# Two-part float16 products in a fused graph and attention kernel: terms with the high part first, the low part behind its own wait

## The chip, the cores and the metric

The kernel runs on one core of a Trainium2 chip. The metric is the device time of one execution in microseconds (us), the median of several runs.

## What is computed

The input x is 128 images of 128 tokens by 512 features, float32; adj is a 0/1 matrix of 128 by 128 for each image. Two layers follow one another, each with a residual sum and a layer norm:

```
x = layernorm(x + L0(x, adj))     # L0: one head, no scaling
x = layernorm(x + L1(x, adj))     # L1: 16 heads of 32, biases, output projection

L0: output = f @ weight; q = f @ wq; k = f @ wk
    alpha = max(q @ k.T, 0) * (adj != 0); alpha = softmax(alpha, axis=rows)
    return alpha @ output
L1: q, k, v = x @ Wq + bq, x @ Wk + bk, x @ Wv + bv, by heads
    scores = where(adj == 0, -inf, q @ k.T / sqrt(32)); attn = softmax(scores)
    return (attn @ v) @ Wo + bo
```

## The kernel before

**Groups.** The 128 images go in 32 groups of four (512 tokens). Each engine runs a fixed list of steps, written out by hand: `PE_ORDER` (TensorE), `ACT_ORDER` (ScalarE), `DVE_ORDER` (VectorE), `POOL_ORDER` (GpSimd) and `SP_ORDER` (SyncE, which issues all DMAs). An entry is (step, number, age); with age 1 the step belongs to the group before, with age 2 to the one before that. So while the first layer of group g is worked on, the second layer of g-1 and the end of g-2 run between its steps. `schedule` (L117) rolls the list out over the groups, and the engines meet only through semaphores.

**Split products.** To keep nearly float32 precision, each operand is held as two float16 parts, HI and LO. A product is three matmuls, HI with HI, HI with LO and LO with HI, summed in PSUM (`split_product`, L410 to L414; all of its matmuls show as L413). ScalarE rounds a PSUM result to the HI part (L581 for most, semaphore `f_hi`; L656 for oT, semaphore `ohi_ready`), then VectorE makes the LO part from the same PSUM bank and the HI part (helper `lo_part`, L665; it raises `f_free` for the projections, `o_ready` for oT, `p0_ready` for p0).

**The steps of TensorE** (`step`, from L440), for one group:
- `t` 0 to 3 (L457): W_A by xT, where W_A is wq times wk transposed; its parts go to bT.
- `alpha` 0, 1 (L466): scores of two images each, xT by bT, in 128-column matmuls. Before the first it waits at L468 until the LO part of the last t is made.
- `z` 0 to 3 (L478): x times the softmax p0, four images of 128 columns in one bank. Before the first it waits at L480 for p0, both parts, of all images. Its parts go to bT as well.
- `g` 0 to 3 (L486): bT by W_0, one image each. It waits at L488 for the LO part of z 3.
- `v`, `q`, `k` (L494 to L513): projections of the first layer's normed output yT. v k waits for image k's yT; q 0 waits for the yT of all four images.
- `S`, `PV`: attention scores and attention times values.
- `fin` 0 to 3 (L541): oT by W_O, one image each. It waits at L542 for both parts of oT.

Order of TensorE around the change, from `PE_ORDER`: ... S 1, t 2, t 3, fin 2 (group before last), alpha 0, alpha 1, v 1, v 2, z 0 to z 3, PV 12 to 15, S 2, g 0, g 1, fin 3, g 2, g 3, v 3, PV 0 to 3, S 3, fin 0, v 0, q 0, k 0, ...

**From g to yT.** After g k, VectorE adds the residual and takes the moments (L779, L782, L784), GpSimd makes scale and shift (L842 to L847), ScalarE norms (L611) and rounds to y_p (L622), GpSimd makes the LO part (L851), and SyncE issues the transposing DMA to yT (L393). In ScalarE's list o 0 (the HI part of oT of image 0) stands between the y_parts of images 2 and the norm0 of image 3.

**Banks.** PSUM has seven ring banks for the projections and scores, given out in the order of TensorE's steps (`ring_free`, L442 to L449), and one bank for PV.

The lines that decide here are:

```
468:  pe.wait_ge(f_free, freed(g, "t", KT - 1))            # alpha, k == 0
480:  pe.wait_ge(p0_ready, image(g, sizes[g]))             # z, k == 0
488:  pe.wait_ge(f_free, freed(g, "z", KT - 1))            # g, k == 0
498:  pe.wait_ge(yT_turned[b], 16 * (g + 1))               # q and k, k == 0, for every image b
542:  pe.wait_ge(o_ready, image(g, k + 1))                 # fin
```

Of the kernel before, what the change touches and what calls it, by code (L numbers as in the profile page):

```python
# [12 lines left out]
P = 128  # L13
# [5 lines left out]
KT = 4  # L19
# [17 lines left out]
OT_BUFS = 2  # L37
# [54 lines left out]
]  # L92

FRONT_JOBS = ("t", "alpha", "z", "g", "q", "k", "v", "fin")
HI_JOBS = ("t", "z", "q", "k", "v")
# [18 lines left out]
    return True  # L114


def schedule(order, sizes):  # L117
    ages = [age for _, _, age in order]
    return [(what, k, p - age) for p in range(min(ages), len(sizes) + max(ages)) for what, k, age in order
            if 0 <= p - age < len(sizes) and taken(what, k, sizes[p - age])]  # L120


def numbered(steps, jobs):
# [3 lines left out]
def graph_layers(nc, x, adj, w0, wq0, wk0, wq, bq, wk, bk, wv, bv, wo, bo, out):  # L127
    images = x.shape[0]
    sizes = group_sizes(images)
    first = [sum(sizes[:g]) for g in range(len(sizes))]  # L130
    pe_steps, act_steps, dve_steps, pool_steps, sp_steps = (
        schedule(order, sizes) for order in (PE_ORDER, ACT_ORDER, DVE_ORDER, POOL_ORDER, SP_ORDER))
    job_at = numbered(pe_steps, FRONT_JOBS)
    hi_at = numbered(act_steps, HI_JOBS)
    freed_at = numbered(dve_steps, FRONT_JOBS)
# [12 lines left out]
    def image(g, k):  # L148
        return first[g] + k
# [11 lines left out]
    with ExitStack() as ctx:  # L161
# [145 lines left out]
        def freed(g, *job):  # L307

            return freed_at[(*job, g)] + 1
# [97 lines left out]

        @block.tensor
        def _(pe):
            def split_product(bank, left, right, k, of, last_inc=None):  # L410

                for n, (a, b) in enumerate([(HI, HI), (HI, LO), (LO, HI)]):
                    mm = pe.matmul(bank, left(a), right(b), start=(k == 0 and n == 0), stop=(k == of - 1 and n == 2))  # L413
                return mm  # L414


            pe.wait_ge(consts_ready, 1)
# [22 lines left out]
            def step(what, k, g):  # L440
                def ring_free(turns):

                    for turn in range(turn_of[what, k, g], turn_of[what, k, g] + turns):
                        if turn >= RING:
                            held, n, of = holders[turn - RING]
                            if held == "sm":
                                pe.wait_ge(sm_ready, softmax(of, n + 1))
                            else:
                                pe.wait_ge(f_free, freed(of, held, n))  # L449

                def bank_for():
                    ring_free(1)
                    return front_bank(g, what, k)

                toks = sizes[g] * P

                if what == "t":  # L457
                    if k == 0:
                        pe.wait_ge(xT_turned, 16 * image(g, sizes[g]))
                    bank = bank_for()  # L460
                    for t in range(KT):
                        if g == 0 and k == 0:
                            pe.wait_ge(wa_split, t + 1)
                        mm = split_product(bank[:, 0:toks], lambda p: W_A[:, p, t, k * P:(k + 1) * P], lambda p: xT[:, 0:sizes[g], p, t, :], t, KT)
                    mm.then_inc(f_full, 1)
                elif what == "alpha":  # L466
                    if k == 0:
                        pe.wait_ge(f_free, freed(g, "t", KT - 1))  # L468
                    bank = bank_for()
                    for n in range(2):  # L470
                        b = 2 * k + n
                        tok = slice(b * P, (b + 1) * P)
                        for t in range(KT):
                            mm = split_product(bank[:, n * P:(n + 1) * P], lambda p: xT[:, b, p, t, :], lambda p: bT[:, p, t, tok], t, KT)
                    mm.then_inc(f_full, 1)
                    if g == 0 and 2 * k + 2 == sizes[0]:
                        bias_product()
                elif what == "z":  # L478
                    if k == 0:
                        pe.wait_ge(p0_ready, image(g, sizes[g]))  # L480
                        pe.wait_ge(xlo_ready, image(g, sizes[g]))
                    bank = bank_for()
                    for n in range(sizes[g]):
                        mm = split_product(bank[:, n * P:(n + 1) * P], lambda p: x_p[:, n, p, k * P:(k + 1) * P], lambda p: p0[:, p, n, :], 0, 1)
                    mm.then_inc(f_full, 1)
                elif what == "g":  # L486
                    if k == 0:
                        pe.wait_ge(f_free, freed(g, "z", KT - 1))  # L488
                        if g == 0:
                            pe.wait_ge(w_split, W0_READY)  # L490
                    bank = bank_for()
                    for t in range(KT):
                        mm = split_product(bank[:, :], lambda p: bT[:, p, t, k * P:(k + 1) * P], lambda p: W_0[:, p, t, :], t, KT)
                    mm.then_inc(f_full, 1)  # L494
                elif what in ("q", "k"):
                    if k == 0:
                        for b in range(sizes[g]):
                            pe.wait_ge(yT_turned[b], 16 * (g + 1))
                        if g == 0:
                            pe.wait_ge(w_split, WQ_READY if what == "q" else WK_READY)  # L500
                    bank = bank_for()
                    w = W_Q if what == "q" else W_K
                    for t in range(KT):
                        mm = split_product(bank[:, 0:toks], lambda p: w[:, p, t, k * P:(k + 1) * P], lambda p: yT[:, 0:sizes[g], p, t, :], t, KT)
                    mm.then_inc(f_full, 1)
                elif what == "v":
                    pe.wait_ge(yT_turned[k], 16 * (g + 1))
                    if g == 0:
                        pe.wait_ge(w_split, WV_READY)
                    bank = bank_for()  # L510
                    for t in range(KT):
                        mm = split_product(bank[:, :], lambda p: yT[:, k, p, t, :], lambda p: W_V[:, p, t, :], t, KT)
                    mm.then_inc(f_full, 1)  # L513
                elif what == "S":
                    if k == 0:
                        for projected in ("q", "k"):
                            pe.wait_ge(f_free, freed(g, projected, KT - 1))
                    ring_free(QUADS)
                    tok = slice(k * P, (k + 1) * P)
                    for t in range(KT):  # L520
                        for n, (a, b) in enumerate([(HI, HI), (HI, LO), (LO, HI)]):
                            for r in range(4):
                                rows = slice(r * DH, (r + 1) * DH)
                                mm = pe.matmul(s_bank(g, k, r)[:, t * P:(t + 1) * P], qk[rows, 0, a, t, tok],  # L524
                                               qk[rows, 1, b, t, tok], start=(n == 0), stop=(n == 2))
                    mm.then_inc(s_full, 1)
                elif what == "PV":
                    n, quad = divmod(k, QUADS)
                    if quad == 0:
                        pe.wait_ge(f_free, freed(g, "v", n))  # L530
                        wait(pe, o_ready, image(g, n))
                        if image(g, n) == 0:
                            pe.wait_ge(bo_added, 1)
                    pe.wait_ge(pT_turned[softmax(g, k) % PT_BUFS], 16 * (softmax(g, k) // PT_BUFS + 1))
                    for m, (a, b) in enumerate([(HI, HI), (HI, LO), (LO, HI)]):
                        for h in range(4):
                            cols = slice((4 * h + quad) * DH, (4 * h + quad + 1) * DH)
                            mm = pe.matmul(pv_bank[h * DH:(h + 1) * DH, quad * P:(quad + 1) * P], v_p[:, a, n, cols],  # L538
                                           pT[:, softmax(g, k) % PT_BUFS, b, h, :], start=(m == 0), stop=(m == 2))
                    mm.then_inc(pv_done, 1)  # L540
                elif what == "fin":  # L541
                    pe.wait_ge(o_ready, image(g, k + 1))  # L542
                    if g == 0:
                        pe.wait_ge(w_split, WO_READY)
                    bank = bank_for()
                    for t in range(KT):
                        mm = split_product(bank[:, :], lambda p: oT[:, k % OT_BUFS, p, t, :], lambda p: W_O[:, p, t, :], t, KT)
                    mm.then_inc(f_full, 1)

            run_steps(pe_steps, step)  # L550
# [343 lines left out]
```

## Time and profile before

| | |
|---|---|
| median of 3 runs | 2512.26 us (2509.77 to 2512.34) |
| the profiled execution's own time | 2509.52 us |
| its span | 2507.7 us |
| TensorE (PE) busy | 97% of the span |
| VectorE, ScalarE, GpSimd busy | 83%, 78%, 51% |
| DMA, hardware queue 1 | 59.0% of the 16 DMA engines' time |
| mean granted clock of TensorE | 0.995 |

The span is the profiled part of the execution; 1.8 us lie around it. In rows of the trace a number in square brackets is the idle time of the engine just before that row, with what ended it. "issue" means that nothing which the profile shows ended it. Starts are us from the span's start. A matmul's shown duration runs past the start of the next one, since they are pipelined; the distance between starts is what one costs.

### The profile page before, as it was taken

To read this page: it belongs to the slowest core of one execution; us is meant where nothing else is said; L and a number is where in the kernel's file an instruction comes from. 1 tells how busy PE (TensorE), PEld (TensorE's weight loads), DVE (VectorE), ACT (ScalarE), POOL (GpSimd) and SP (SyncE) were. 2 spreads that over 40 slices of the span, in tenths; PEclk is the share of its full clock that TensorE was granted. 3 is DMA by queue.
4 is the path that set the end of the run, shared out by engine and by line. 5 is a ranking of instruction groups with operands and counts; after the bars stand their busy time and mean duration, and the time that the engine had idled before them with its cause. 6 is when DMAs were issued, how large, how long until landed. Compare 5 with 4: busy or idle time off the path is not lost.

```text
span 2507.7 us, 70006 instructions
## 1 busy us (share of the span) xinstructions
PE 2421.3 (97%) x24648; PEld 1247.3 (50%) x24648; DVE 2093.6 (83%) x7508; ACT 1959.3 (78%) x6286; POOL 1267.1 (51%) x1800
## 2 busy tenths in 40 slices
PE   8899999999999999999999999999999999999996
PEld 4444555544555545555445555445555445554452
DVE  5688888888888888888888888888888888888887
ACT  4578777878877888778787778788778787787877
POOL 0255554455554455554555544554544555545555
PEclk9999999999999999999999999999999999999998
DMA  6266655566665566555666556655556665665646
GB/s 175 63 115 119 129 113 110 116 125 119 119 121 100 113 132 123 107 119 112 117 124 125 113 111 113 127 119 121 115 107 112 134 119 106 120 113 116 130 89 119
DMA packets 888046, 293.22 MB, mean 117 GB/s; under 512 B 834832, under 2 KB 851216, under 8 KB 887696
## 3 DMA queue, kind: packets, MB, share of 16 engines
q1 hardware_dynamic: 887696, 288.75, 59.0%
q8 instruction: 196, 3.21, 0.6%
q14 instruction: 154, 1.26, 0.2%
HBM read 49.55 MB, written 33.55 MB: 33 GB/s over the span
## 4 chain that ended last, share of the span: by engine, by line
PE 64%; DVE 9%; POOL 9%; ACT 7%; issue 5%; DMA 5%; SPq 1%; ACTq 0%; POOLq 0%; DVEq 0%
PE ring L413 59%; ACT e L639 3%; POOL y_p L851 3%; PE pv_bank L538 3%; DVE sm L800 3%; DMA yT<-y_p 2%; DMA pT<-p_p 2%; PE ring L524 2%; POOL ln L845 2%; DVE ln L782 2%; DVE y_sb L779 2%; POOL yb L867 1%; ACT p_p L649 1%; ACT y_sb L611 1%; POOL ln L847 1%
## 5 line engine op out<-in xcount | busy, mean ns | idle before, releaser
L855 POOL TENSOR_TENSOR e<-e,einv 128x512 f32<-128x512 f32 x512 | 585.1, 1153 | 968.4 <-DVE einv L811 968.0
L639 ACT ACTIVATE e<-sm,nmax 128x128 f32<-128x128 f32 x2048 | 789.9, 388 | 7.8 <-DVE nmax L800 7.8
L800 DVE CUSTOM_DVE_ANT_0 sm<-ring,maskb 128x128 f32<-128x128 f32 x2048 | 460.7, 281 | 35.3 <-PE ring L524 35.2
L665 DVE SCALAR_TENSOR_TENSOR p_p<-e,p_p 128x512 f16<-128x512 f32 x512 | 445.8, 876 | 48.9 <-ACT p_p L649 44.8
L649 ACT ACTIVATE p_p<-e 128x512 f16<-128x512 f32 x512 | 314.2, 621 | 184.0 <-DMA pT<-p_p 141.3
L413 PE MATMUL ring<-W_O,oT 128*128 128x512 f16 x1536 | 357.0, 383 | 36.4 <-DVE oT L665 35.8
L639 ACT ACTIVATION_READ_ACCUMULATOR e<-sm,nmax 128x1 f32 x2048 | 386.1, 189 | 0.0
L413 PE MATMUL ring<-yT,W_Q 128*128 128x512 f16 x1536 | 347.4, 379 | 12.2 <-DMA yT<-y_p 10.9
L413 PE MATMUL ring<-W_V,yT 128*128 128x512 f16 x1536 | 348.9, 380 | 4.6 <-DMA yT<-y_p 4.6
L413 PE MATMUL ring<-xT,W_A 128*128 128x512 f16 x1536 | 347.5, 379 | 0.3 <-DMA xT<-x_p 0.3
L413 PE MATMUL ring<-W,bT 128*128 128x512 f16 x1536 | 342.0, 379 | 2.0 <-DVE bT L665 2.0
L413 PE MATMUL ring<-yT,W_K 128*128 128x512 f16 x1536 | 341.9, 379 | 0.0
L413 PEld LDWEIGHTS ring<-W_O,oT 128*128 128x128 f16 x1536 | 148.1, 98 | 218.3 <-DVE oT L665 42.1
L413 PEld LDWEIGHTS ring<-yT,W_Q 128*128 128x128 f16 x1536 | 145.7, 98 | 196.2 <-issue 25.7
L413 PEld LDWEIGHTS ring<-yT,W_K 128*128 128x128 f16 x1536 | 149.1, 98 | 184.0 <-issue 7.5
L413 PEld LDWEIGHTS ring<-W_V,yT 128*128 128x128 f16 x1536 | 149.1, 98 | 180.4 <-DMA yT<-y_p 5.5
L413 PEld LDWEIGHTS ring<-W,bT 128*128 128x128 f16 x1536 | 147.7, 98 | 179.2 <-DVE bT L665 2.4
L413 PEld LDWEIGHTS ring<-xT,W_A 128*128 128x128 f16 x1536 | 144.8, 98 | 174.6 <-DMA xT<-x_p 2.2
L611 ACT ACTIVATE y_sb<-y_sb,ln 128x512 f32<-128x512 f32 x128 | 104.1, 814 | 154.2 <-POOL ln L847 154.1
L788 DVE SCALAR_TENSOR_TENSOR qk<-ring,bqk,qk 128x512 f16<-128x512 f32 x256 | 181.5, 743 | 37.9 <-ACT qk L583 37.6
L867 POOL TENSOR_TENSOR yb<-y_sb,bo_all 128x512 f32<-128x512 f32 x128 | 178.4, 1394 | 52.4 <-DVE z_sb L820 52.4
L581 ACT ACTIVATE bT<-ring 128x512 f16<-128x512 f32 x256 | 151.3, 591 | 56.1 <-PE ring L413 46.7
(84 smaller groups left out, 3335.1 us busy)
## 6 DMA issues: line engine op xcount, KB each, us to landing
x_sb<-in_x SPq DMA_DIRECT2D x128, 256.0 KB, 2.7
out_x<-z_sb SPq DMA_DIRECT2D x128, 256.0 KB, 2.9
adj_i<-in_adj SPq DMA_DIRECT2D x32, 256.0 KB, 2.9
pT<-p_p SPq DMA_TRANSPOSE x512, 3.3
xT<-x_p SPq DMA_TRANSPOSE x128, 2.9
yT<-y_p SPq DMA_TRANSPOSE x128, 2.9
y_sb<-in_L_gnn_wq SPq DMA_DIRECT2D x1, 1024.0 KB, 5.5
yb<-in_L_gnn_wk SPq DMA_DIRECT2D x1, 1024.0 KB, 7.9
```

The costliest lines, as they stand in the source:

```text
L413: mm = pe.matmul(bank, left(a), right(b), start=(k == 0 and n == 0), stop=(k == of - 1 and n == 2))
L538: mm = pe.matmul(pv_bank[h * DH:(h + 1) * DH, quad * P:(quad + 1) * P], v_p[:, a, n, cols], pT[:, softmax(g, k) % PT_BUFS, b, h, :], start ...
L581: i = act.activation(dst, src, ACT.Copy, scale=scale)
L611: act.activation(y_sb[:, k, :], y_sb[:, k, :], ACT.Identity, bias=ln0[:, k, 10:11], scale=ln0[:, k, 9:10]).then_inc(y_ready, 1)
L639: act.activation(e1[:, softmax(g, k) % E_BUFS, h, :], sm[:, softmax(g, k) % SM_BUFS, h, :], ACT.Exp, scale=-1.0, bias=nmax[:, softmax(g, k ...
L649: act.activation(p_p[:, softmax(g, k) % P_BUFS, HI, :], e1[:, softmax(g, k) % E_BUFS, :, :].rearrange("p h m -> p (h m)"), ACT.Copy, scale ...
L665: return dve.scalar_tensor_tensor(out=dst, in0=src, scalar=scale, in1=hi, op0=ALU.mult, op1=ALU.subtract)
L788: dve.scalar_tensor_tensor(out=qk[:, n, LO, k, 0:toks], in0=front_bank(g, what, k)[:, 0:toks], scalar=bqk[:, n, k:k + 1], in1=qk[:, n, HI, ...
L800: last = dve.tensor_tensor_reduce(out=sm[:, softmax(g, k) % SM_BUFS, h, :], in0=s_bank(g, n, quad)[:, h * P:(h + 1) * P], in1=maskb[:, n, ...
L851: pool.tensor_tensor(y_p[:, k, LO, :], y_sb[:, k, :], y_p[:, k, HI, :], ALU.subtract).then_inc(ylo_ready, 1)
L855: pool.tensor_tensor(e1[:, n, :, :], e1[:, n, :, :], einv[:, n, :].unsqueeze(2).to_broadcast([P, 4, P]), ALU.mult).then_inc(e_normed, 1)
L867: pool.tensor_tensor(yb[:, k, :], y_sb[:, k, :], bo_all[:, :], ALU.add).then_inc(yb_ready, 1)
```

## The change

`split_product` stays for t, z, q, k and v. For alpha, g and fin two helpers take its place: `high_terms` issues the two terms that need only the HI part of the newly made operand, `low_term` the third. In alpha the new operand is the right one (bT), in g (bT) and fin (oT) the left one. The matmuls are the same in number and shape, in another order, with these waits:

- alpha 0 waits for the HI part of t 3, runs the high terms of its first image (8 matmuls), and only then waits for the LO part of t 3.
- z 0 waits for xlo as before, and for p0 image by image.
- g 0 runs its high terms, tile by tile, behind the HI part of z t, then its low terms, tile by tile, behind the LO part of z t. g 1 to 3 have the new order of terms (8 high, 4 low) without waits.
- fin k waits for the HI part of oT, runs 8 high terms, then waits for the LO part and runs 4 low terms.

`schedule` also takes a list of steps for the end, which is empty for every engine, so the steps and their order stay as they were.

```diff
+PE_TAIL = ""
...
-def schedule(order, sizes):
+def schedule(order, tail, sizes):
     ages = [age for _, _, age in order]
-    return [(what, k, p - age) for p in range(min(ages), len(sizes) + max(ages)) for what, k, age in order
-            if 0 <= p - age < len(sizes) and taken(what, k, sizes[p - age])]
+    last = []
+    for row in tail.split():
...
+    steady = [(what, k, p - age) for p in range(min(ages), len(sizes) + max(ages)) for what, k, age in order
+                if 0 <= p - age < len(sizes) and taken(what, k, sizes[p - age])]
+    return [step for step in steady if step not in ending] + last
...
+            BOTH_READY, NEW_LEFT, NEW_RIGHT = (
+                ((HI, HI), (HI, LO), (LO, HI)), ((HI, HI), (HI, LO), (LO, HI)), ((HI, HI), (LO, HI), (HI, LO)))
...
+            def high_terms(bank, left, right, k, of, terms):
+
+                for n, (a, b) in enumerate(terms[:2]):
+                    pe.matmul(bank, left(a), right(b), start=(k == 0 and n == 0), stop=False)
+
+            def low_term(bank, left, right, k, of, terms):
+
+                a, b = terms[2]
+                return pe.matmul(bank, left(a), right(b), start=False, stop=(k == of - 1))
...
                 elif what == "alpha":
                     if k == 0:
-                        pe.wait_ge(f_free, freed(g, "t", KT - 1))
+                        pe.wait_ge(f_hi, his_done(g, "t", KT - 1))
                     bank = bank_for()
-                    for n in range(2):
+
+                    def scores(part, n):
                         b = 2 * k + n
                         tok = slice(b * P, (b + 1) * P)
                         for t in range(KT):
-                            mm = split_product(bank[:, n * P:(n + 1) * P], lambda p: xT[:, b, p, t, :], lambda p: bT[:, p, t, tok], t, KT)
+                            mm = part(bank[:, n * P:(n + 1) * P], lambda p: xT[:, b, p, t, :], lambda p: bT[:, p, t, tok], t, KT, NEW_RIGHT)
+                        return mm
+
+                    for n in range(2):
+                        scores(high_terms, n)
+                        if k == 0 and n == 0:
+                            pe.wait_ge(f_free, freed(g, "t", KT - 1))
+                        mm = scores(low_term, n)
                     mm.then_inc(f_full, 1)
...
                 elif what == "z":
+                    bank = bank_for()
                     if k == 0:
-                        pe.wait_ge(p0_ready, image(g, sizes[g]))
                         pe.wait_ge(xlo_ready, image(g, sizes[g]))
-                    bank = bank_for()
                     for n in range(sizes[g]):
+                        if k == 0:
+                            pe.wait_ge(p0_ready, image(g, n + 1))
...
                 elif what == "g":
-                    if k == 0:
-                        pe.wait_ge(f_free, freed(g, "z", KT - 1))
-                        if g == 0:
-                            pe.wait_ge(w_split, W0_READY)
+                    if k == 0 and g == 0:
+                        pe.wait_ge(w_split, W0_READY)
                     bank = bank_for()
...
                     for t in range(KT):
-                        mm = split_product(bank[:, :], lambda p: bT[:, p, t, k * P:(k + 1) * P], lambda p: W_0[:, p, t, :], t, KT)
+                        if k == 0:
+                            pe.wait_ge(f_hi, his_done(g, "z", t))
+                        dense(high_terms, t)
+                    for t in range(KT):
+                        if k == 0:
+                            pe.wait_ge(f_free, freed(g, "z", t))
+                        mm = dense(low_term, t)
...
                 elif what == "fin":
-                    pe.wait_ge(o_ready, image(g, k + 1))
+                    pe.wait_ge(ohi_ready, image(g, k + 1))
...
                     for t in range(KT):
-                        mm = split_product(bank[:, :], lambda p: oT[:, k % OT_BUFS, p, t, :], lambda p: W_O[:, p, t, :], t, KT)
+                        dense(high_terms, t)
+                    pe.wait_ge(o_ready, image(g, k + 1))
+                    for t in range(KT):
+                        mm = dense(low_term, t)
                     mm.then_inc(f_full, 1)
```

## Rows read from the trace of the kernel before

**Rows 1.** The page, busy us of each engine, share of the span.
```profile
PE 2421.3 (97%) x24648; PEld 1247.3 (50%) x24648; DVE 2093.6 (83%) x7508; ACT 1959.3 (78%) x6286; POOL 1267.1 (51%) x1800
```

**Rows 2.** TensorE's waits, 75 to 2420 us: total us, times, longest.
```profile
PE ring L413 <- DVE oT L665: 27.2, 31, 1.1
PE ring L413 <- DMA yT<-y_p: 10.7, 20, 1.6
PE ring L413 <- DVE p L665: 2.2, 3, 1.0
...
PE ring L413 <- issue: 1.3, 7, 0.2
```

**Rows 3.** Timeline of TensorE, one group: fin 0 and q 0.
```profile
1046.87 2.76 PE L413 MATMUL ring<-W_O,oT 128*128 128x512 f16 x12 [0.88 <-DVE oT L665]
...
1052.85 2.75 PE L413 MATMUL ring<-yT,W_Q 128*128 128x512 f16 x12 [0.62 <-DMA yT<-y_p]
```

**Rows 4.** Timeline of the same group, ScalarE and VectorE on oT.
```profile
1045.51 0.58 ACT L656 ACTIVATE oT<-pv_bank 128x512 f16<-128x512 f32 x1
...
1046.12 0.69 DVE L665 SCALAR_TENSOR_TENSOR oT<-pv_bank,oT 128x512 f16<-128x512 f32 x1 [2.11 <-ACT oT L656]
```

**Rows 5.** The chain of waits, 1020 to 1130 us: start us, us, what.
```profile
1027.21 0.81 PE pv_bank L538 x48
...
1052.60 0.25 issue
...
1103.26 0.81 PE pv_bank L538 x48
```

**Rows 6.** Instructions on yT, 967 to 978 us: ns min/median/max, first and last start.
```profile
L413 PE MATMUL ring<-yT,W_Q x7: 377/379/379, 976.7 to 978.0; 128*128 128x512 f16 x7
L393 SPq DMA_TRANSPOSE yT<-y_p x4: 1231/1236/1310, 968.8 to 973.7; - x4
...
DMA to landing us min/median/max: 2.7/3.4/4.3
```

**Rows 7.** Instructions on yT, 660 to 673 us.
```profile
L413 PE MATMUL ring<-yT,W_Q x9: 379/379/379, 671.1 to 672.9; 128*128 128x512 f16 x9
L393 SPq DMA_TRANSPOSE yT<-y_p x4: 1231/1240/1314, 663.0 to 667.9; - x4
...
DMA to landing us min/median/max: 2.7/2.9/3.6
```

**Rows 8.** Timeline of TensorE at the start, alpha and g of group 0, alpha of 1.
```profile
40.20 4.48 PE L413 MATMUL ring<-bT,xT 128*128 128x128 f16 x48 [3.25 <-DVE bT L665]
...
52.64 10.53 PE L413 MATMUL ring<-W,bT 128*128 128x512 f16 x48 [1.42 <-DVE bT L665]
...
106.66 2.85 PE L413 MATMUL ring<-bT,xT 128*128 128x128 f16 x48 [1.42 <-DVE bT L665]
```

**Rows 9.** Timeline of ScalarE at the start, HI part of t 3 of group 0.
```profile
36.99 0.60 ACT L581 ACTIVATE bT<-ring 128x512 f16<-128x512 f32 x1 [0.19 <-PE ring L413]
```

**Rows 10.** Timeline of TensorE, alpha 0, 1 and z 0 to 3 of a middle group.
```profile
1016.51 2.84 PE L413 MATMUL ring<-bT,xT 128*128 128x128 f16 x48
...
1024.37 2.84 PE L413 MATMUL ring<-p,x_p 128*128 128x128 f16 x48
```

**Rows 11.** Stretches: busy PE, PEld, DVE, ACT, POOL, then granted clock, DMA share, GB/s.
```profile
40.20:44.50 4.30, 4.30 (x48) 4.30 (x49) 1.81 (x8) 0.65 (x3) 0.00 (x0) 0.60 0.00 0
...
100.00:2400.00 2300.00, 2254.78 (x23227) 1164.84 (x23226) 1958.39 (x7087) 1835.86 (x5931) 1193.52 (x1680) 1.00 0.60 116
```

**Rows 12.** Timeline around 796 us, VectorE's low parts of p0 and TensorE's z.
```profile
795.61 1.24 DVE L665 SCALAR_TENSOR_TENSOR p<-e,st,p 128x128 f16<-128x128 f32 x4
...
796.91 2.85 PE L413 MATMUL ring<-p,x_p 128*128 128x128 f16 x48 [0.98 <-DVE p L665]
```

**Rows 13.** The chain of waits, last fin: start us, us, what.
```profile
2497.10 0.61 ACT oT L656
...
2498.48 2.78 PE ring L413 x12
```

More of the change, by code:

```diff
@@ L92 @@
 ]
+PE_TAIL = ""
+ACT_TAIL = ""
+DVE_TAIL = ""
+POOL_TAIL = ""
+SP_TAIL = ""
 FRONT_JOBS = ("t", "alpha", "z", "g", "q", "k", "v", "fin")
@@ L114, in taken @@
     return True
-def schedule(order, sizes):
+def schedule(order, tail, sizes):
     ages = [age for _, _, age in order]
-    return [(what, k, p - age) for p in range(min(ages), len(sizes) + max(ages)) for what, k, age in order
-            if 0 <= p - age < len(sizes) and taken(what, k, sizes[p - age])]
+    last = []
+    for row in tail.split():
+        what, k, back = row.split(".")
+        last.append((what, int(k), len(sizes) - 1 - int(back)))
+    ending = set(last)
+    steady = [(what, k, p - age) for p in range(min(ages), len(sizes) + max(ages)) for what, k, age in order
+                if 0 <= p - age < len(sizes) and taken(what, k, sizes[p - age])]
+    return [step for step in steady if step not in ending] + last
 def numbered(steps, jobs):
@@ L131, in graph_layers @@
     pe_steps, act_steps, dve_steps, pool_steps, sp_steps = (
-        schedule(order, sizes) for order in (PE_ORDER, ACT_ORDER, DVE_ORDER, POOL_ORDER, SP_ORDER))
+        schedule(order, tail, sizes) for order, tail in (
+            (PE_ORDER, PE_TAIL), (ACT_ORDER, ACT_TAIL), (DVE_ORDER, DVE_TAIL), (POOL_ORDER, POOL_TAIL), (SP_ORDER, SP_TAIL)))
     job_at = numbered(pe_steps, FRONT_JOBS)
@@ L409, in _, with split_product @@
         def _(pe):
-            def split_product(bank, left, right, k, of, last_inc=None):
-                for n, (a, b) in enumerate([(HI, HI), (HI, LO), (LO, HI)]):
+            BOTH_READY, NEW_LEFT, NEW_RIGHT = (
+                ((HI, HI), (HI, LO), (LO, HI)), ((HI, HI), (HI, LO), (LO, HI)), ((HI, HI), (LO, HI), (HI, LO)))
+            def split_product(bank, left, right, k, of):
+                for n, (a, b) in enumerate(BOTH_READY):
                     mm = pe.matmul(bank, left(a), right(b), start=(k == 0 and n == 0), stop=(k == of - 1 and n == 2))
                 return mm
+            def high_terms(bank, left, right, k, of, terms):
[4 more added lines that the diff above has]
+                return pe.matmul(bank, left(a), right(b), start=False, stop=(k == of - 1))
             pe.wait_ge(consts_ready, 1)
@@ L486, in step, with dense @@
                 elif what == "g":
-                    if k == 0:
-                        pe.wait_ge(f_free, freed(g, "z", KT - 1))
-                        if g == 0:
-                            pe.wait_ge(w_split, W0_READY)
+                    if k == 0 and g == 0:
+                        pe.wait_ge(w_split, W0_READY)
                     bank = bank_for()
+                    def dense(part, t):
+                        return part(bank[:, :], lambda p: bT[:, p, t, k * P:(k + 1) * P], lambda p: W_0[:, p, t, :], t, KT, NEW_LEFT)
                     for t in range(KT):
-                        mm = split_product(bank[:, :], lambda p: bT[:, p, t, k * P:(k + 1) * P], lambda p: W_0[:, p, t, :], t, KT)
+                        if k == 0:
[5 more added lines that the diff above has]
+                        mm = dense(low_term, t)
                     mm.then_inc(f_full, 1)
@@ L545, in step, with dense @@
                     bank = bank_for()
+                    def dense(part, t):
+                        return part(bank[:, :], lambda p: oT[:, k % OT_BUFS, p, t, :], lambda p: W_O[:, p, t, :], t, KT, NEW_LEFT)
                     for t in range(KT):
-                        mm = split_product(bank[:, :], lambda p: oT[:, k % OT_BUFS, p, t, :], lambda p: W_O[:, p, t, :], t, KT)
+                        dense(high_terms, t)
+                    pe.wait_ge(o_ready, image(g, k + 1))
+                    for t in range(KT):
+                        mm = dense(low_term, t)
                     mm.then_inc(f_full, 1)
```

## The prediction
> **What bounds the kernel now.** I read the page's busy shares first: TensorE is busy 2421 us, 97% of the span, and VectorE, next to it, 83% [rows 1]. TensorE is close to full, so only its 86 us of idle time (2507.7 less 2421.3) can be won, and the second view, its waits, says whose they are [rows 2]. Between 75 and 2420 us it waits 31 times for the LO part of oT, once a group, 27.2 us in all. It waits 20 times for the yT DMA (10.7 us) and 7 times with no releaser named (1.3 us). The timeline of one group [rows 3] shows both: fin 0 starts 0.88 us late, at 1046.87; then v 0; then q 0 starts 0.62 us late at 1052.85. The oT rows give fin 0's wait from inside: ScalarE makes the HI part from 1045.51 to 1046.09, VectorE the LO part from 1046.12 to 1046.81 [rows 4]. With fin behind the HI part it could start 0.72 us earlier (0.69 for the operation and 0.03 ahead of it; TensorE is free from 1046.87 less 0.88, 1045.99).
>
> The third view decides what that is worth. The chain of waits does not pass through this fin: it leaves TensorE at the end of PV 15 (1027.21 + 0.81 = 1028.02), goes through ScalarE, VectorE (the scores, then g's residual and moments), GpSimd and the last yT DMA, which lands at 1052.60, and comes back to TensorE 0.25 us later, at q 0 [rows 5]. From q 0 TensorE runs on to the end of the next PV 15, 1104.07. So a group's period is a loop of 24.8 us outside TensorE and 51.2 us on it, and fin 0 lies in the part that runs beside the 24.8.
>
> Does this hold in the other groups? In the one before, the idle time of q 0 is one of the seven that are put down to "issue". The last yT DMA is issued at 973.7 and the quickest of the four takes 2.7 us, so it lands near 976.4 [rows 6]; with 0.25 us on top that is the 976.7 at which q 0 starts. I count these seven as yT waits too: 27 of the 30 q 0 in the stretch are released by yT. The other three are like the one at 671.1, where the last DMA was issued at 667.9 and landed near 670.6 [rows 7]: there TensorE itself was last, by some 0.2 to 0.3 us (671.1 less 670.6 and 0.25).
>
> **The change part by part.** The number of matmuls and weight loads is the same.
>
> *fin 0, steady groups.* It starts 0.72 us earlier 31 times, 22 us in all. In the 27 groups in which yT releases q 0, v 0 or q 0 then waits 0.72 us longer, and nothing is left: 0. What is late next is named: the last yT DMA. Its own path is not touched, since ScalarE's o 0, VectorE's o 0 and g 3 start when they did. In the three others the gain is their slack, about 0.25 each: **0.8 us** (bounds 0 and 2.2, three times 0.72). fin 1 to 3 have no wait in steady groups: 0.
>
> *alpha and g, steady groups.* No wait of theirs is in the stretch beyond the first 120 us, so there is nothing to remove: 0. In the reordered products the last matmul of a step ends where it did.
>
> *alpha 0 of group 0.* It waits 3.25 us for the LO part of t 3, until 40.20 [rows 8], though the HI part was there at 37.59 [rows 9]. Eight of its 48 matmuls move ahead. At full clock 48 take a shown 2.84 us [rows 10]; here they took 4.48, since the granted clock averaged 0.60 from 40.20 to 44.50, that is partly the lower level of 1.2 GHz [rows 11]. Eight matmuls are worth 0.45 us at 2.4 GHz (8 of 48 of about 2.7) and 0.9 at 1.2 GHz. I take **0.9**, as the clock fell after the idle time that mostly stays. If it does not fall, 4.48 less 2.84 comes on top of 0.45: 2.1. Bounds 0.45 and 2.1.
>
> *g 0 of group 0.* It waits 1.42 us for the LO part of z 3 [rows 8]. The eight high matmuls last 8 x 0.216 = 1.73 us (0.216: 10.53 less the last one's 0.38, by 47), longer than the wait, so the wait goes whole: **1.4** (bounds 0.7, if the HI parts come one by one, and 1.4). This step leads straight to the first yT DMA, so it is on the path.
>
> *alpha 0 of group 1.* Idle 1.42 [rows 8]: the LO part follows the HI part by one VectorE operation of 0.69, and eight 128-column matmuls fill 0.45 of that: **0.45** (0 to 0.7). g 0 of group 1 also loses a wait of 0.63, but the chain goes on from z, not from there: 0, at most 0.6.
>
> *z image by image.* Three times TensorE waits for the p0 of image 3 (2.2 us in all [rows 2]); one is at 796.91, idle 0.98, with four LO parts made in 1.24 us, one every 0.31 [rows 12]. Started at image 0, each image's three matmuls (0.17 us) run in the gaps, and the step ends 0.17 us after the last part and not 0.67: 0.5 each, and this is on the chain, ahead of PV 15. **1.5** (0 to 2.2).
>
> *The last fin.* oT's HI part is there at 2497.71, fin starts at 2498.48 and ends the kernel's chain [rows 13]: 2497.71 + 0.05 against 2498.48, **0.7** (0.6 to 0.8). The other late fins of the end stand beside exp and pT work that sets the time there: 0.
>
> *The new waits.* About 14 more semaphore waits in a group. If they are satisfied I take 0: in a middle group z's 48 matmuls take 2.84 us, the same as alpha's 48 [rows 10], though z asks for four banks and alpha for two. On the TensorE part of the loop lie only four of them (alpha's and z's, since g comes after PV 15). Upper bound 0.06 us each, the delay from the end of oT's LO part to fin 0 [rows 3, 4]: 4 x 0.06 x 31, 7 us lost.
>
> **Sum:** 0.8 + 0.9 + 1.4 + 0.45 + 1.5 + 0.7 = 5.8 us. The profiled execution took 2509.5 (its span of 2507.7 and 1.8 around it, which stay), so 2503.7 by it; it was the fastest of what was measured, 2.7 below the median of 2512.3, which would become **2506.5**. A measurement of this kernel can tell about 0.2 %, 5.0 us, from no change. With the bounds (2 to 9 us gained, not all at one end) and the spread of the runs, this case's own range is 2502 to 2511.
>
> **The rule that speaks against it.** What the row shows: with 0.88 us and up to 1.6 us of idle time in every group, the granted clock was 1.00 over 2300 us, with 45 us of idle in it [rows 11]. The change gathers the short waits into one longer ahead of q 0, 0.9 to 1.4 us in most groups and 2.3 in one (its 1.6 and 0.7). The Trainium skill, page "TensorE: Matmul & The Clock Gate", section "A second HAM failure mode: psum-queue depth-cycling", says that frequent short idles of TensorE between bursts of matmuls make its clock swing between the two levels. By it the steady groups should already run at times at 1.2 GHz; the trace does not agree for idles of these lengths, and the sum stays as it is.
>
> **Rivals.**
> 1. *The fin waits are won in full.* The last yT DMA comes earlier too, or q 0 was bound by TensorE. For it: seven q 0 are not put down to the DMA, and their idle of about 0.2 us is little [rows 2]. Against: the landing 0.25 us ahead of q 0 [rows 5, 6]. Time: 27 groups more by 0.72, 20 us more: 2487. Chance 0.12.
> 2. *The gain of the start is taken back.* The loop of the first groups is closed by a path of ScalarE or the DMAs that does not start from these steps; only the last fin and a part of z stay, 1 to 2 us: about 2511. Chance 0.15.
> 3. *Slower: the clock falls at the gathered wait.* Its place is q 0, with k 0 to k 2 behind it. The 3.25 us of idle time at the start were followed by the lower level [rows 8, 11]; the gathered waits come nearer to that. One fall costs about 1.6 us (4.48 less 2.84), on the chain, since q 0 to PV 15 is on it. In all 30 groups: 48 less 6, 42 us slower, 2554. It is slower by over 0.2 % from 7 groups on (7 x 1.6 less 5.8 is over 5.0). Against it: the longest wait of the steady part, 1.6 us, was followed by no fall [rows 2, 11]. Chance 0.07, the price of satisfied waits at its upper bound with it.
>
> That the change does nothing where it is placed is, for alpha and g of steady groups, part of the forecast.
>
> **How the numbers follow.** Forecast 0.66, rivals 0.12, 0.15, 0.07. The forecast's 5.8 lies just over the 5.0 us that can be told: two thirds of it count as faster, 0.43, and with rival 1 this makes 0.55. The rest of it and rival 2 are within 0.2 %: 0.38. Slower 0.07. The range reaches above to rival 2 with the runs' spread, 2513, and below to a part of rival 1, 2498; the ends of rivals 1 and 3 stay out, together under 2 in 10.
>
> **What would show it.** TensorE's waits for oT in the steady stretch fall from 27 us to about 5, at 0.16 each, and those for yT rise from 10.7 by about 20, now also at v 0. The distance from one q 0 to the next stays near 76 us (24.8 and 51.2). The last yT DMA still lands 0.25 us ahead of q 0. At the start g 0 follows z without idle time, and alpha 0 of group 1 comes some 2.3 us before 106.66. Wrong it would be if that distance shrinks by 0.7 (rival 1), if the waits for yT do not rise, or if the granted clock drops in the middle (rival 3).

## The result and the profile after

The changed kernel takes 2505.06 us (median of 15 runs, 2501.55 to 2507.24), the kernel before in the same rounds 2511.04 us (15 runs, 2507.46 to 2512.89). The ratio is 0.9978, 95% interval 0.9972 to 0.9985: 6.0 us by the medians, 3.8 to 7.0 by the interval, against 5.8 forecast.

The two profiled executions differ by less, 2507.24 against 2509.52 us, spans of 2505.4 and 2507.7. The one of after is the slowest of its 15 runs, the one of before faster than its median. So the traces show where time is won and lost, and the size of the whole comes from the medians.

TensorE's waits from 75 to 2420 us, which answer to [rows 2] (total us, times, longest):

```profile
PE ring L428 <- DMA yT<-y_p: 30.4, 32, 2.1
PE ring L434 <- ACT oT L705: 6.1, 28, 1.1
...
PE ring L434 <- ACT bT L630: 0.7, 1, 0.7
```

L434 is a high term, L439 a low term, L428 a product that was not split up. The waits for oT fell from 27.2 to 6.1 us and those for yT rose from 10.7 to 30.4: of 21.1 us taken away at fin, 19.7 came back at yT. (The prediction counted the seven waits named "issue", 1.3 us, as yT waits. There are none now, so by its count 18.4 us came back.) The waits for p0, 2.2 us, are gone. The timeline of the group of [rows 3], TensorE and then ScalarE's HI part:

```profile
1045.98 1.90 PE L434 MATMUL ring<-W_O,oT 128*128 128x512 f16 x8 [0.17 <-ACT oT L705]
1047.72 1.03 PE L439 MATMUL ring<-W_O,oT 128*128 128x512 f16 x4
1048.86 2.76 PE L428 MATMUL ring<-W_V,yT 128*128 128x512 f16 x12
1052.64 1.67 PE L428 MATMUL ring<-yT,W_Q 128*128 128x512 f16 x7 [1.02 <-DMA yT<-y_p]
```

```profile
1045.35 0.58 ACT L705 ACTIVATE oT<-pv_bank 128x512 f16<-128x512 f32 x1
```

fin 0 starts 0.05 us after the HI part and waits 0.17 instead of 0.88; q 0 waits 1.02 instead of 0.62. v 0 also starts some 0.3 us later than it could: fin 0's twelve matmuls cost 2.6 us, which would put it at 1048.57 and not at 1048.86. The chain of waits, to be laid beside [rows 5]:

```profile
1027.04 0.81 PE pv_bank L580 x48
...
1052.39 0.24 issue
...
1103.05 0.81 PE pv_bank L580 x48
```

From the end of PV 15 (1027.85) to q 0 (1052.64) it is still 24.8 us, and 51.2 us from there to the next end of PV 15. The distance from q 0 of group 1 to q 0 of group 31 measures this over all groups; first the kernel before, then after:

```profile
140.35 2.75 PE L413 MATMUL ring<-yT,W_Q 128*128 128x512 f16 x12 [0.37 <-DMA yT<-y_p]
...
2422.36 2.75 PE L413 MATMUL ring<-yT,W_Q 128*128 128x512 f16 x12 [0.25 <-DMA yT<-y_p]
```

```profile
139.54 2.75 PE L428 MATMUL ring<-yT,W_Q 128*128 128x512 f16 x12 [1.66 <-DMA yT<-y_p]
...
2420.58 2.75 PE L428 MATMUL ring<-yT,W_Q 128*128 128x512 f16 x12 [0.98 <-DMA yT<-y_p]
```

30 groups took 2282.0 us before and 2281.0 after: 76.07 and 76.03 a group. Of the 2.3 us between the spans, 0.8 were there at q 0 of group 1, 1.0 came over 30 groups, and 0.5 behind the last q 0. The 30 groups would have won 2.7 us and not 1.0 if one of them, at 747 us, had not lost 1.7 to a lower clock (see rival 3 below).

The start, after:

```profile
37.85 0.62 PE L434 MATMUL ring<-bT,xT 128*128 128x128 f16 x8 [0.69 <-ACT bT L630]
40.41 0.40 PE L439 MATMUL ring<-bT,xT 128*128 128x128 f16 x4 [1.94 <-DVE bT L714]
...
47.77 2.84 PE L428 MATMUL ring<-p,x_p 128*128 128x128 f16 x48
50.45 1.89 PE L434 MATMUL ring<-W,bT 128*128 128x512 f16 x8
...
65.82 5.30 PE L428 MATMUL ring<-W_V,yT 128*128 128x512 f16 x12 [4.84 <-DMA yT<-y_p]
70.91 3.06 PE L428 MATMUL ring<-yT,W_Q 128*128 128x512 f16 x12
```

and the two rows of before that answer to the last two:

```profile
67.81 4.43 PE L413 MATMUL ring<-W_V,yT 128*128 128x512 f16 x12 [4.64 <-DMA yT<-y_p]
72.16 2.75 PE L413 MATMUL ring<-yT,W_Q 128*128 128x512 f16 x12
```

g 0 starts 2.2 us earlier than in [rows 8], at the very end of z, and v 0 2.0 us earlier. But v 0's twelve matmuls then take 5.1 us to the start of q 0, against 4.35, since more of them fall in a stretch at the lower clock: 0.7 us of the gain is lost there, and another 0.3 in q 0, whose twelve matmuls take 2.90 us to the start of k 0 (70.91 to 73.81) against 2.59 (72.16 to 74.75). The first products had started 0.2 us later than in the profile before (W_A by xT at 26.64 against 26.43), which has nothing to do with the change.

### The profile page after: what moved, and what is told of

Its sections match the earlier page's. It is cut to its first block, busy times and chain, and to the rows that moved or that the text cites. A ratio compares the mean times of both kernels' runs of the same rounds, so it can differ in the third digit from the quotient of the medians.

```text
span 2505.4 us, 70006 instructions
## 1 busy us (share of the span) xinstructions
PE 2429.6 (97%) x24648; PEld 1248.0 (50%) x24648; DVE 2090.5 (83%) x7508; ACT 1963.7 (78%) x6286; POOL 1269.8 (51%) x1800
## 4 chain that ended last, share of the span: by engine, by line
PE 65%; POOL 11%; DVE 8%; ACT 6%; issue 5%; DMA 4%; SPq 0%; ACTq 0%; POOLq 0%; DVEq 0%
PE ring L428 49%; PE ring L434 7%; POOL y_p L900 4%; DMA yT<-y_p 4%; PE ring L439 3%; PE pv_bank L580 3%; DVE sm L849 3%; ACT e L688 3%; POOL ln L894 2%; PE ring L566 2%; DVE ln L831 2%; DVE y_sb L828 2%; POOL yb L916 2%; POOL ln L896 1%; ACT y_sb L660 1%
## 5 line engine op out<-in xcount | busy, mean ns | idle before, releaser
L688 ACT ACTIVATION_READ_ACCUMULATOR e<-sm,nmax 128x1 f32 x2048 | 394.5, 193 | 0.0
L428 PE MATMUL ring<-yT,W_Q 128*128 128x512 f16 x1536 | 349.4, 381 | 30.8 <-DMA yT<-y_p 30.8
L428 PE MATMUL ring<-W_V,yT 128*128 128x512 f16 x1536 | 350.3, 381 | 6.3 <-DMA yT<-y_p 5.5
L428 PE MATMUL ring<-xT,W_A 128*128 128x512 f16 x1536 | 347.5, 379 | 0.7 <-DMA xT<-x_p 0.7
L428 PE MATMUL ring<-yT,W_K 128*128 128x512 f16 x1536 | 341.9, 379 | 0.0
L434 PE MATMUL ring<-W_O,oT 128*128 128x512 f16 x1024 | 247.2, 385 | 10.7 <-ACT oT L705 9.3
L428 PEld LDWEIGHTS ring<-yT,W_Q 128*128 128x128 f16 x1536 | 146.1, 98 | 217.0 <-issue 48.3
L434 PE MATMUL ring<-W,bT 128*128 128x512 f16 x1024 | 242.2, 379 | 0.0
L428 PEld LDWEIGHTS ring<-yT,W_K 128*128 128x128 f16 x1536 | 148.9, 98 | 184.9 <-issue 8.7
L428 PEld LDWEIGHTS ring<-W_V,yT 128*128 128x128 f16 x1536 | 148.0, 98 | 185.6 <-DMA yT<-y_p 13.0
L428 PEld LDWEIGHTS ring<-xT,W_A 128*128 128x128 f16 x1536 | 144.8, 98 | 175.0 <-DMA xT<-x_p 2.9
L714 DVE SCALAR_TENSOR_TENSOR bT<-ring,bT 128x512 f16<-128x512 f32 x256 | 171.8, 687 | 13.9 <-ACT bT L630 13.9
L632 ACT ACTIVATE qk<-ring,bqk 128x512 f16<-128x512 f32 x256 | 167.1, 679 | 19.9 <-PE ring L428 16.1
```

Of the source, the lines that this page charges most:

```text
L632: i = act.activation(dst, src, ACT.Identity, bias=bias, scale=scale)
L688: act.activation(e1[:, softmax(g, k) % E_BUFS, h, :], sm[:, softmax(g, k) % SM_BUFS, h, :], ACT.Exp, scale=-1.0, bias=nmax[:, softmax(g, k ...
L714: return dve.scalar_tensor_tensor(out=dst, in0=src, scalar=scale, in1=hi, op0=ALU.mult, op1=ALU.subtract)
```

## The experiments

Four kernels ask which part of the change gives the time and what releases q 0.

**fin alone.** The kernel before with only this:

```diff
                 elif what == "fin":
-                    pe.wait_ge(o_ready, image(g, k + 1))
+                    pe.wait_ge(ohi_ready, image(g, k + 1))
...
+                        dense(high_terms, t)
+                    pe.wait_ge(o_ready, image(g, k + 1))
+                    for t in range(KT):
+                        mm = dense(low_term, t)
```

> The kernel before with the change in fin alone (8 high terms behind the HI part of oT, 4 low terms behind the LO part). Theory (q 0 is released by the last yT DMA, so an earlier fin 0 only lengthens the wait for yT): 1 to 3 us faster than before, from the last fin and the few groups in which TensorE is last; waits for oT in the steady stretch fall to about 6 us, those for yT rise by about 20. Rival (the fin waits are won): 20 us faster, ratio 0.992.

2509.56 us against 2510.77, ratio 0.9994 (0.9985 to 1.0003). Its waits in the steady stretch:

```profile
PE ring L416 <- DMA yT<-y_p: 30.3, 33, 1.9
PE ring L422 <- ACT oT L675: 4.9, 27, 0.4
```

The fin waits are gone, the yT waits have taken their place, and 1.2 us remain, which the interval does not tell from no change. The rival's 20 us lie far outside it.

**The change without fin.** The changed kernel with the fin of before.

> The changed kernel with fin as it was before: alpha, z and g changed. Theory (the gain lies in the first two groups and in the z steps that wait): 3 to 5 us faster than before, with the oT waits at 27 us in the steady stretch as before and the yT waits at 10 us. Rival (fin is the gain): no difference from before.

2504.12 us, ratio 0.9976 (0.9967 to 0.9985): 6.7 us by the medians, above the range expected, though the interval (3.8 to 8.3) reaches into it. The waits are as they were:

```profile
PE ring L428 <- DVE oT L707: 27.2, 30, 1.9
PE ring L428 <- DMA yT<-y_p: 10.5, 22, 1.4
```

**The kernel before with an earlier yT.** One step of GpSimd is moved, nothing on TensorE:

```diff
-    ("fin", 2, 2), ("nm", 4, 1), ("residual1", 2, 1), ("nm", 5, 1), ("g", 0, 0), ("residual1", 3, 1), ("g", 1, 0),
+    ("fin", 2, 2), ("nm", 4, 1), ("residual1", 2, 1), ("nm", 5, 1), ("g", 0, 0), ("g", 1, 0), ("residual1", 3, 1),
```

> The kernel before with one step of GpSimd moved: residual1 of image 3 behind g 1 instead of ahead of it, which takes its 1.3 us and its wait for VectorE's fin 3 off the path from g to yT. fin as before. Theory: yT's last DMA lands some 0.6 us earlier (then ScalarE's o 0 stands in front of norm0 3), TensorE is free for q 0 only 0.34 us earlier than now because fin 0 still waits 0.88: about 0.3 us a group, 8 to 10 us faster than before. Rival (yT's path does not set the period): no difference.

2501.54 us, ratio 0.9963 (0.9949 to 0.9977), 9.2 us faster. So the path from g to yT does set the period. fin is as it was, but its waits are 6.5 us shorter, while those for yT hardly changed:

```profile
PE ring L413 <- DVE oT L665: 20.7, 31, 1.3
PE ring L413 <- DMA yT<-y_p: 11.7, 18, 1.0
```

**The change with the earlier yT.** The same move in the changed kernel.

> The changed kernel with the same move on GpSimd. Theory: now fin 0 starts behind the HI part and the earlier yT can be used in full: 0.6 us a group more than the change alone, about 18 us, so about 24 us faster than before, more than the sum of the two alone. Rival (the two are independent, or the period is set elsewhere): the gain of the change (6 us) plus that of the move, no more.

2492.82 us, ratio 0.9929 (0.9917 to 0.9942): 18.0 us faster than before, the fastest version of all. About 24 were expected. The two alone give 6.0 and 9.2, in sum 15.2. The 2.8 us above the sum are less than the intervals can tell (about 5 us either way, an estimate from the three intervals), so that the two help each other is not shown here; that they do not do so by 9 us is. The chain of waits of one group suggests why the rest is missing (start us, us, what):

```profile
1037.99 0.81 PE pv_bank L580 x48
1038.82 0.28 ACT oT L705
1039.10 0.22 issue
1039.32 0.81 ACT y_sb L660
1040.15 0.64 ACT y_p L671
1040.86 1.17 POOL y_p L900
1042.03 1.16 SPq L405
1043.23 2.81 DMA yT<-y_p
1046.05 0.34 issue
1046.38 10.52 PE ring L428 x48
```

The path now leaves TensorE only at the end of PV 3 and passes through the HI part of oT, which stands in ScalarE's list ahead of the norm of image 3, then through SyncE's issue of the DMA. The 7.6 us from there to q 0 hold 6.0 us of TensorE's work (S 3 0.8, fin 0 and v 0 2.6 each), and q 0 still waits.

Four more kernels split the rest of the gain and tried that new bound.

**z alone.** The kernel before with p0 asked for image by image.

> The kernel before with the change in z alone (p0 asked for image by image). Theory: three groups in the profiled execution had a visible wait for p0, 0.5 us each: 1 to 3 us faster, ratio 0.9993 or a little under, as other executions may have more such groups. Rival (z gives the 4 us that the rest of the sum does not account for): 4 to 6 us faster.

2506.71 us against 2508.57, ratio 0.9995 (0.9986 to 1.0003): 1.9 us by the medians.

**alpha and g alone.**

> The kernel before with the change in alpha and g alone. Theory: the first two groups give 0.9 + 1.4 + 0.45 us, nothing in steady groups: 2 to 4 us faster. Rival (the gain of the start is taken back in the loop of the first groups): under 1 us. The step from alpha 0 of group 0 to the end of alpha of group 1 shows in the profile as some 2 us earlier in either case.

2506.10 us, ratio 0.9991 (0.9982 to 0.9999): 2.5 us. The three parts alone add up to 1.2 + 1.9 + 2.5 = 5.6 us, against 6.0 for the whole. The intervals of fin alone and of z alone reach past no change, and that of alpha and g ends just short of it, so this sum does not prove how the gain is shared out. What is clear of noise is that the change without fin is as fast as the whole.

**PV 0 to 3 ahead of v 3**, with the residual step moved:

```diff
-    ("g", 1, 0), ("fin", 3, 2), ("g", 2, 0), ("g", 3, 0), ("v", 3, 1), ("PV", 0, 1), ("PV", 1, 1), ("PV", 2, 1),
-    ("PV", 3, 1), ("S", 3, 1), ("fin", 0, 1), ("v", 0, 0), ("q", 0, 0), ("k", 0, 0), ("k", 1, 0), ("k", 2, 0),
+    ("g", 1, 0), ("fin", 3, 2), ("g", 2, 0), ("g", 3, 0), ("PV", 0, 1), ("PV", 1, 1), ("PV", 2, 1),
+    ("PV", 3, 1), ("v", 3, 1), ("S", 3, 1), ("fin", 0, 1), ("v", 0, 0), ("q", 0, 0), ("k", 0, 0), ("k", 1, 0), ("k", 2, 0),
```

> The changed kernel with the residual step moved (as in the run before) and with PV 0 to 3 ahead of v 3 on TensorE, so that ScalarE's o 0 does not stand in front of norm0 3. Theory: in that kernel the chain went from the end of PV 3 through o 0, norm0 3 and y_parts 3 to the last yT DMA; g 3's scale and shift was there 0.27 us before norm0 3 started, so the gain is at most 0.27 us a group, 0 to 8 us against the kernel with the residual moved. If instead PV then waits for its pT DMA, it is slower than that one.

2575.96 us, ratio 1.0271 (1.0257 to 1.0285): 67 us slower than before. The one clause of the expectation that says "slower" came true, in a size that I had not named:

```profile
PE pv_bank L580 <- DMA pT<-p_p: 51.7, 30, 3.0
PE ring L428 <- DMA yT<-y_p: 43.5, 43, 2.1
```

PV 3 waits 1.7 us a group for its pT, and the yT waits grow as well.

**The norm of image 3 ahead of o 0** on ScalarE, with the residual step moved:

```diff
-    ("o", 0, 1), ("norm0", 3, 0), ("y_parts", 3, 0), ("v", 3, 1),
+    ("norm0", 3, 0), ("y_parts", 3, 0), ("o", 0, 1), ("v", 3, 1),
```

> The changed kernel with the residual step moved, and on ScalarE norm0 3 and y_parts 3 ahead of o 0. Theory: norm0 3 gains at most 0.27 us a group (its input is there only then), but the HI part of oT comes some 1.2 us later and fin 0 waits about 1.2 us: TensorE is last at q 0 in more groups, so between 8 us faster and 8 us slower than the kernel with the residual moved alone. If the yT wait disappears from TensorE's list and the oT wait takes its place, fin 0 has become the bound.

2508.35 us against 2509.27, ratio 0.9996 (0.9987 to 1.0004). With the residual moved alone the ratio was 0.9929, so this is some 17 us slower, outside the 8 us expected. The waits changed hands in full:

```profile
PE ring L434 <- ACT oT L705: 47.0, 29, 3.5
...
PE ring L428 <- DMA yT<-y_p: 0.6, 2, 0.4
```

fin 0 waits 1.6 us a group, not 1.2, and the yT wait is left at only two places: TensorE itself has become last at nearly every q 0.

**Twelve more satisfied waits.**

```diff
                     for n in range(sizes[g]):
-                        if k == 0:
-                            pe.wait_ge(p0_ready, image(g, n + 1))
+                        pe.wait_ge(p0_ready, image(g, n + 1))
```

> The changed kernel with twelve more waits a group in z, all long satisfied (the wait for p0 is repeated in z 1 to 3, ahead of every three matmuls). It prices a satisfied wait on the part of TensorE that sets the period. Theory (free): within 0.1 % of the changed kernel, and z's 48 matmuls still take a shown 2.84 us. Rival (0.06 us each): 12 x 0.06 x 31 = 22 us slower than the changed kernel, 16 us slower than before.

2502.01 us against 2508.57, ratio 0.9977 (0.9965 to 0.9988), the same as the change without them (0.9978). z of a middle group:

```profile
1020.76 2.84 PE L428 MATMUL ring<-p,x_p 128*128 128x128 f16 x48
```

A satisfied wait cost nothing that shows here: 2.84 us for the 48 matmuls, as in [rows 10]. The 22 us of the rival are outside the interval.

**What fin is worth where yT comes earlier.** The changed kernel with the residual moved, and the fin of before.

> The changed kernel with the residual step moved, and fin as it was before. Against the same kernel with the new fin it prices fin where yT comes earlier. Theory (fin is worth something only where TensorE is last at q 0, which is more often so here): fin is worth 4 to 6 us here against 1 us in the order as it was; this kernel is at 2497 to 2499. Rival (fin is worth 1 us in either): 2494.

2496.02 us against 2509.27, ratio 0.9946 (0.9932 to 0.9960). With the new fin it was 0.9929, so fin is worth 0.0017 of 2510 us, 4.3 us here, against 1.5 by the ratio alone in the old order. The interval of that difference, by the two given, is about 4.7 us either way (an estimate), so neither the 4.3 us nor that fin is worth more here is shown; the kernel itself is 1 us faster than the range I gave.

```profile
PE ring L428 <- DVE oT L707: 21.4, 31, 1.9
PE ring L428 <- DMA yT<-y_p: 10.6, 19, 0.9
```

## Why the prediction was right, and where it was not

**The main step held.** fin 0 was to start 0.72 us earlier in every group and give nothing, as yT releases q 0. oT waits were to fall to about 5 us and fell to 6.1; yT waits were to rise by about 20 and rose by 19.7, partly at v 0. fin alone is 1.2 us faster, for 0.8 + 0.7 forecast, with an interval that includes no change. Moving one step on the path to yT, which does not touch TensorE, gave 9.2 us. Rival 1 (2487 us) is ruled out by the run with fin alone.

**That 5.8 and 6.0 us lie so near each other is in part luck.** One term of the start was twice too large, the gain of the start shrank on its way, one group of the profiled execution lost 1.7 us to the clock, and the interval of the measured 6.0 goes from 3.8 to 7.0.

**alpha 0 of group 0 was sized wrongly,** 0.9 us for 0.45 measured. I took the saved matmuls to be matmuls at the lower clock. In the trace of after, the 40 that remain start at 40.41 and the next product at 44.28, 3.87 us; before, 48 took 4.32 (40.20 to 44.52). So the eight that went ahead saved 0.45 us, which is what eight cost at 2.4 GHz: the lower level took in the remaining ones as before, and the product became shorter by its full-speed part.

**g 0 and alpha of group 1 came out in their sizes, but not all of it lasted.** Between the start of z and that of g 0 there are now 2.68 us against 4.27, 1.6 for 1.4 forecast. alpha of group 1 gave its 0.45: the first product of that group was 0.94 us earlier than before (91.94 against 92.88), and v 1, which follows alpha, is 1.39 earlier (107.96 against 109.35). The sign that alpha 0 of group 1 would come some 2.3 us before 106.66 was missed: it starts at 104.99, 1.7 us before, and 0.7 of that only because it no longer waits for the LO part.

What I had not seen comes behind g 0. v 0's wait for yT stays (4.84 us), the clock falls there as it did before, and it stays low for longer: v 0 and q 0 together take back 1.0 us. A further 0.6 went in group 1, where the chain of waits spends 0.65 us at SyncE ahead of the last yT DMA, for 0.07 before. Of 2.75 us forecast 0.8 are left at q 0 of group 1 in the profiled pair, 1.0 if counted from the first product. The traces of the other kernels show how typical this is. The table counts from the first product of W_A by xT to q 0 of group 1, for the kernels in which the residual step was not moved (us):

| kernel | v 0 to q 0, group 0 | first product to q 0 of group 1 |
|---|---|---|
| before | 4.35 | 113.92 |
| fin alone | 4.67 | 114.55 |
| z alone | 4.50 | 113.37 |
| the change | 5.09 | 112.90 |
| the change without fin | 5.09 | 111.89 |
| alpha and g alone | 4.26 | 111.07 |
| twelve more satisfied waits | 5.10 | 112.05 |

Each is one execution, and they scatter by over 1 us. The mean of the three without the new alpha and g is 113.95, of the four with them 111.98: some 2.0 us for 2.75. So rival 2 (the gain of the start is taken back) came true for about a quarter of it, not for all, and the profiled execution of after is the poorest of the four.

**z** was forecast at 1.5 us in three groups; alone it measured 1.9, with an interval that includes no change. The waits for p0 are gone from the trace of after. With the 0.8 of fin 0 the forecast for the 30 groups was 2.3 us; they won 1.0, or 2.7 without the loss at 747 us.

**The last fin:** the HI part ends at 2496.13, fin starts at 2496.17, as forecast, but from the last q 0 to the end only 0.5 us are won, for 0.7.

```profile
2495.52 0.61 ACT oT L705
...
2496.17 1.90 PE ring L434 x8
```

**Rival 3 happened once.** In the group in which I had put the gathered wait at 2.3 us it became 2.09, and the clock fell behind it:

```profile
747.29 4.44 PE L428 MATMUL ring<-yT,W_Q 128*128 128x512 f16 x12 [2.09 <-DMA yT<-y_p]
751.56 3.62 PE L428 MATMUL ring<-yT,W_K 128*128 128x512 f16 x16
```

```profile
747.30:750.80 3.50, 3.50 (x9) 1.30 (x10) 3.42 (x28) 2.70 (x14) 2.13 (x5) 0.51 1.00 218
752.00:2400.00 1648.00, 1621.86 (x16706) 835.76 (x16705) 1401.58 (x5054) 1318.31 (x4246) 854.75 (x1202) 1.00 0.60 117
```

The second fence has the stretches, the granted clock third from the end: 0.51 for 3.5 us, then 1.00 to 2400. q 0's twelve matmuls take 4.27 us to the start of k 0 instead of 2.59: 1.7 us, the price that the rival named (1.6). Four such groups would have eaten the gain, seven would have made the kernel slower by more than the prediction took as clear, and there was one. Behind it TensorE is idle for 26 us of 1648, in pieces of up to 1.6 us, and no product there takes as much as half a microsecond longer than at 2.4 GHz. The Trainium skill, page "TensorE: Matmul & The Clock Gate", section "A second HAM failure mode: psum-queue depth-cycling", says that frequent short idles make the clock swing between its levels. This trace does not agree for idles of these lengths.

## What to carry to other kernels

Before counting a removed wait as gain, look at what releases the next wait on the same engine: if its releaser was started before the removed wait, the time only moves from one wait to the other (here 21 us left fin and 18 to 20 came back at yT). Shortening the path that ends in that next wait gave more, 9 us for one step moved in a list. Whether that also makes the removed wait worth more was expected and not shown (4.3 us with about 4.7 either way). Splitting a product so that its high terms go ahead cost nothing on TensorE where the waits are satisfied (51.2 us from q 0 to PV 15 in both profiles), and it pays where the low part comes straight from the step before, as in the first groups and at the end.

## What the runs showed of the hardware that was not expected

How much of v 0 of the first group runs at the lower clock differs from one trace to the next. It waits over 4.4 us for yT in each of them, and the clock falls near its start. Brought forward by 2 us in the kernel after, v 0 lay wholly in the lower level (granted clock over v 0, before and then after, third number from the end):

```profile
67.81:72.20 4.39, 4.39 (x13) 1.57 (x14) 3.84 (x5) 1.03 (x2) 4.05 (x3) 0.61 0.77 175
```

```profile
65.80:71.00 5.20, 5.18 (x13) 1.88 (x14) 4.64 (x6) 0.86 (x2) 3.94 (x3) 0.50 0.75 169
```

By these two alone one would say that the low stretch ends at a fixed time and does not move with the work. The kernel with alpha and g alone refutes that. Its v 0 starts at 65.91, as early as after, but its clock is back at full well before:

```profile
69.50:71.00 1.50, 1.40 (x7) 0.50 (x6) 1.50 (x4) 0.60 (x1) 0.45 (x1) 1.00 0.78 175
```

Of the four kernels of the table above with the new alpha and g three had v 0 whole in the lower level and one had not. What decides it was not found.

A single idle of 2.09 us in the middle of the kernel was followed by the lower level, while those of 1.7 us and less in the middle of the profiles before and after were not, nor were idles of 1.90 and 1.94 us in the profiles of fin alone and of the twelve more waits. The length alone does not decide, though: in the profile of the kernel with PV 0 to 3 moved ahead one of 1.90 us was followed by it, and one of 2.35 us was not.

That kernel cost some 86 us against the one it was made from (ratios 1.0271 and 0.9929), for a step brought forward by one product of 2.6 us. In the two profiles, whose spans differ by 87.2 us, the waits for pT grew by 51.2 and those for yT by 19.4. The granted clock fell in the middle too, as here behind an idle of 2.17 us (timeline, then the stretch with its granted clock of 0.50):

```profile
914.74 0.35 PE L580 MATMUL pv_bank<-pT,v_p 128*32 128x128 f16 x12 [2.17 <-DMA pT<-p_p]
915.03 4.32 PE L428 MATMUL ring<-W_V,yT 128*128 128x512 f16 x12
```

```profile
916.10:919.50 3.40, 3.40 (x20) 1.13 (x22) 1.16 (x2) 1.09 (x3) 2.93 (x4) 0.50 0.00 0
```

Between 75 and 2410 us six products of twelve matmuls show 3.9 to 4.5 us in place of 2.75, together some 9 us of the remaining 17; where the other 8 went was not looked for.
